# Pairwise bilinear products of 16 fields on 8 cores: the batch and the pairs are divided differently among the cores, and results are handled in blocks of one PSUM bank

### What is the reference?

```python
row_idx, col_idx = np.triu_indices(16, k=1)
p = emb_inputs[:, row_idx]                                  # [4096, 120, 256]
q = emb_inputs[:, col_idx]
out = jnp.einsum('bpe,pef->bpf', p, weight) * q + bias      # [4096, 120, 256]
```

### Which lines change?

A core takes 1,024 rows of the batch (four groups of rows) and 60 of the 120 pairs (two groups of pairs). The pairs are written in a core's local names of the fields, which differ between the two groups; the host sorts inputs and outputs accordingly. A pair has four blocks, each of one half of the output features and 512 of the rows. A block fills one PSUM bank, has 6 matmuls of 512 columns, one multiplication, one addition of bias and one store of 256 KB; there are 8 banks and 10 result slots of one block each. TensorE warms up with 8 matmuls of 512 columns in place of 19 of 256. ScalarE makes the hi parts of w and x, GpSimd the lo parts of w and of five blocks of x, VectorE the other lo parts of x (39 blocks). A field of x (1 MB) now goes into one of 5 slots that are used again. The dictionary SEVEN_FROM is empty, so FAST is false for every pair and only the branches of plain blocks run. The diff, cut:

```diff
...
-ROWS = BATCH // CORES
-HALVES = EMBED // P
...
+BATCH_GROUPS, PAIR_GROUPS = 4, 2
+ROWS = BATCH // BATCH_GROUPS
+COLS = ROWS // 2
+B, A, C, D = (range(4 * n, 4 * n + 4) for n in range(4))
+BLOCKS_OF_FIELDS = [(0, 1, 3, 2), (1, 3, 2, 0)]
+LOCAL = [[4 * block + n for block in blocks for n in range(4)] for blocks in BLOCKS_OF_FIELDS]
+PAIRS = [(B[i], B[j]) for i in range(4) for j in range(i + 1, 4)]
+PAIRS += [(tail, head) for head in [*A, *C[:2]] for tail in B]
+PAIRS += [(tail, head) for tail in B for head in C[2:]]
+PAIRS += [(tail, head) for tail in D for head in C]
+PAIRS += [(C[i], C[j]) for i in range(4) for j in range(i + 1, 4)]
...
+HALF = [0, 0, 1, 1]
+PART = [1, 0, 0, 1]
+W_AT = {(1, 0): 0, (0, 0): 1, (0, 1): 2, (1, 1): 3}
+ORDER = (1, 2, 0, 3)
...
+SEVEN_FROM = {}
+FAST = [SEVEN_FROM.get(tail, N) <= n for n, (tail, _) in enumerate(PAIRS)]
...
+RAW_SLOTS, SPLIT_SLOTS, X_SLOTS = 6, 4, 5
+RESULT_SLOTS, CORNER_SLOTS = 10, 4
+VECTOR_PAIRS = 2
+SUM_LEAD, HI_LEAD, LOAD_LEAD = 3, 2, 7
+X_SLOT = dict(zip([*B, *A, *C, *D], [0, 1, 2, 3, 4, 0, 1, 2, 3, 4, 0, 1, 2, 2, 2, 2]))
...
+X_LOADS = {3: [A[1]], 7: [A[2]], 10: [A[3]], 14: [C[0]], 18: [C[1]], 22: [C[2]], 25: [C[3]], 28: [D[0]],
+           36: [D[1]], 41: [D[2]], 45: [D[3]]}
...
+def multiplied_beside(n):
+    before = n - 1
+    made = []
...
+    else:
+        made += [(n, block) for block in ORDER[:-1]]
+    return made
...
+BANK, PREVIOUS = bank_tenants()
...
+        w_raw = sb("w_raw", [P, RAW_SLOTS, 2 * W_BLOCKS, P], F32)
+        w_hi = sb("w_hi", [P, SPLIT_SLOTS, SEVEN, P], F32R)
+        w_lo = sb("w_lo", [P, SPLIT_SLOTS, SEVEN, P], F32R)
+        x_raw = sb("x_raw", [P, X_SLOTS, 4, COLS], F32)
+        x_hi = sb("x_hi", [P, SPLIT_BLOCKS, COLS], F32R)
+        x_lo = sb("x_lo", [P, SPLIT_BLOCKS, COLS], F32R)
+        result = sb("result", [P, RESULT_SLOTS, COLS], F32)
...
+            def load_weights(n):
+                if n >= RAW_SLOTS:
+                    wait_w_lo(sp, n - RAW_SLOTS)
+                sp.dma_start(w_raw[:, n % RAW_SLOTS, 0:W_BLOCKS], weight[n]).then_inc(w_loaded[n % RAW_SLOTS], 16)
 
...
+                sp.dma_start(x_raw[:, slot], x[field]).then_inc(x_loaded[field], 16)
+            def store(n, what):
+                slot = result_slot(n, what)
+                sp.wait_ge(biased, MULTIPLIED_AT[n, what])
+                sp.dma_start(out[n, :, min(what, 3), columns(n, what)], result[:, slot, columns(n, what)]
                              ).then_inc(stored[slot], 16)
 
-            for k in range(HALVES):
-                sp.dma_start(x_raw[:, 0, k], x_first[k]).then_inc(first_field_loaded[k], 16)
-            for is_field, index in FIRST_LOADS:
-                load_field(index) if is_field else load_pair(index)
...
+            for k, m in enumerate(FIRST_X):
+                sp.dma_start(x_raw[:, 0, RAW_OF[m]], x[B[0], :, RAW_OF[m]]).then_inc(first_x_loaded[k], 16)
+            load_weights(1)
+            load_field(B[1])
+            load_weights(2)
             sp.dma_start(bias_sb[:], bias).then_inc(bias_loaded, 16)
-            for is_field, index in SECOND_LOADS:
-                load_field(index) if is_field else load_pair(index)
-            load(due for due in LOADS if due[0] < LOAD_LEAD)
-            for u, (n, halves, _) in enumerate(UNITS):
-                if halves.start == 0:
-                    load(due for due in LOADS if due[0] == n + LOAD_LEAD)
-                sp.wait_ge(biased, u + 1)
-                store(u)
+            load_field(B[2])
+            load_weights(3)
+            load_field(B[3])
+            load_weights(4)
+            load_weights(5)
+            load_field(A[0])
+            for n in range(N):
+                for at in ([6, 7] if n == 0 else [n + LOAD_LEAD]):
+                    if at < N:
+                        load_weights(at)
+                for field in X_LOADS.get(n, []):
+                    load_field(field)
+                for made in multiplied_beside(n):
+                    store(*made)
+                m = MULTIPLIED_AT[n, what] - 1
+                if m >= RESULT_SLOTS:
+                    dve.wait_ge(stored[m % RESULT_SLOTS], 16 * (m // RESULT_SLOTS))
+                cols = columns(n, what)
+                nc.vector.tensor_tensor(result[:, m % RESULT_SLOTS, cols], bank(n, what),
+                                        x_raw[:, X_SLOT[head], min(what, 3), cols], ALU.mult
+                                        ).then_inc(multiplied, 1)
...
+                        if n > 0:
+                            multiply(n - 1, ORDER[-1])
+                        multiply(n, ORDER[0])
...
+                    multiply(n, ORDER[1])
...
+                    multiply(n, ORDER[2])
...
+            def make_w_lo(n):
+                pool.wait_ge(w_hi_made, n - VECTOR_PAIRS + 1)
+                raw, split = w_parts(n)
+                nc.gpsimd.tensor_tensor(w_lo[:, n % SPLIT_SLOTS, split], w_raw[:, n % RAW_SLOTS, raw],
+                                        w_hi[:, n % SPLIT_SLOTS, split].bitcast(F32), ALU.subtract
+                                        ).then_inc(w_lo_made, 1)
...
+            def product(to, n, w_at, field, m, start, stop, cols=slice(0, COLS), onto=False):
+                slot, at = n % SPLIT_SLOTS, split_block(field, m)
+                for t, (w, xs) in enumerate([(w_lo, x_hi), (w_hi, x_lo), (w_hi, x_hi)]):
+                    done = nc.tensor.matmul(to, w[:, slot, w_at], xs[:, at, cols], start=start and t == 0,
+                                            stop=stop and t == 2,
+                                            skip_group_check=onto)
                 return done
 
-            for _ in range(WARM_UP):
-                nc.tensor.matmul(xw[:, PSUM_SLOTS - 1, 0, 0:WARM_COLUMNS], ones[:, 0:P], ones,
-                                 start=True, stop=True)
-            for k in range(HALVES):
-                first, last = k == 0, k == HALVES - 1
-                pe.wait_ge(first_x_hi_made, k + 1)
-                pe.wait_ge(w_hi_made, k + 1)
-                for half in range(HALVES):
-                    products(0, half, k, [(w_hi, x_hi)], first, False)
-                pe.wait_ge(vector_w_split, k + 1)
-                for half in range(HALVES):
-                    products(0, half, k, [(w_lo, x_hi)], False, False)
-                pe.wait_ge(first_x_split, k + 1)
-                for half in range(HALVES):
-                    done = products(0, half, k, [(w_hi, x_lo)], False, last)
-            done.then_inc(summed, 1)
-            for u, (n, halves, rows) in enumerate(ALL_UNITS[1:], 1):
-                row = WALK[n][0]
-                new_row = row > 0 and n == FIRST_AS_ROW[row] and halves.start == 0
-                if u >= PSUM_SLOTS:
-                    pe.wait_ge(multiplied, u - PSUM_SLOTS + 1)
-                if n in HEAD_PAIRS:
-                    pe.wait_ge(w_hi_made, W_PIECES_DONE[n])
-                    if new_row:
-                        pe.wait_ge(head_x_hi_made, row)
-                    for half in range(HALVES):
-                        for k in range(HALVES):
-                            products(u, half, k, [(w_hi, x_hi)], k == 0, False)
-                    wait_w_split(pe, n)
-                    for half in range(HALVES):
-                        for k in range(HALVES):
-                            products(u, half, k, [(w_lo, x_hi)], False, False)
-                    if new_row:
-                        pe.wait_ge(x_split, row)
-                    for half in range(HALVES):
-                        for k in range(HALVES):
-                            done = products(u, half, k, [(w_hi, x_lo)], False, k == HALVES - 1)
+            def plain_block(n, what):
+                tail, place = PAIRS[n][0], min(what, 3)
+                wait_bank(pe, n, what)
+                for k in range(2):
+                    m = X_AT[k, PART[place]]
+                    wait_x(tail, m)
+                    done = product(bank(n, what), n, W_AT[HALF[place], k], tail, m, k == 0, k == 1,
+                                   columns(n, what))
+                done.then_inc(block_summed, 1)
...
+                    if not late:
+                        plain_block(n - 1, ORDER[-1])
+                    wait_w_lo(pe, n)
+                    plain_block(n, ORDER[0])
...
+                    plain_block(n, ORDER[1])
+                    plain_block(n, ORDER[2])
...
+            def add_bias(n, what):
+                m, cols = MULTIPLIED_AT[n, what], columns(n, what)
+                half = HALF[min(what, 3)]
+                act.wait_ge(multiplied, m)
+                place = result[:, result_slot(n, what), cols]
+                nc.scalar.activation(place, place, ACT_IDENTITY, bias=bias_sb[:, n, half:half + 1]
+                                     ).then_inc(biased, 1)
...
+                if n + HI_LEAD < N:
+                    make_w_hi(n + HI_LEAD)
+                for field, m in X_HI.get(n, []):
```

(190 more changed lines are left out.)

552 lines of the change are left out of this document (344 added, 208 removed).

### What does the profiler show before the change?

The page is one execution under the profiler, slowest core; times in us unless marked ns, Lnnn a source line. Parts: engine busy times, 40 slices in busy tenths (PEclk is TensorE's granted clock), DMA queues, the critical chain, the costliest instruction groups (busy, mean ns, idle before and its releaser), DMA issues.

```text
span 339.3 us, 4704 instructions; the slowest of 8 cores (337.5 to 339.3 us)
## 1 busy us (share of the span) xinstructions
PE 331.6 (98%) x1471; PEld 273.4 (81%) x1471; DVE 212.9 (63%) x226; ACT 166.7 (49%) x251; POOL 147.6 (43%) x64
## 2 busy tenths in 40 slices
PE   6999999999999999999999999999999999999995
PEld 4788888888888888888888888888888888888884
DVE  2978766566585555556565555556576776768853
ACT  3176454544444455544445555444445554544553
POOL 0145445454444525344453535344344645365420
PEclk9999999999999999999999999999999999999999
DMA  6999999999999999999999999999999999998485
GB/s 173 298 327 338 298 344 295 354 275 357 301 329 328 311 327 321 326 321 319 313 323 299 349 312 333 322 317 329 328 297 327 283 316 277 294 283 303 178 258 178
DMA packets 30408, 103.19 MB, mean 304 GB/s; under 512 B 3376, under 2 KB 4144, under 8 KB 30384
## 3 DMA queue, kind: packets, MB, share of 16 engines
q1 hardware_dynamic: 29952, 102.57, 95.9%
q10 hardware_dynamic: 432, 0.33, 0.5%
HBM read 39.97 MB, written 62.91 MB: 303 GB/s over the span
## 4 chain that ended last, share of the span: by engine, by line
PE 96%; DMA 2%; DVE 1%; SPq 0%; issue 0%; DVEq 0%
PE xw L316 96%; DMA w_raw<-w_head 2%; SPq L190 0%; DVE w_lo L229 0%; DVE x_lo L234 0%; DVE w_hi L223 0%; DVE result L288 0%; DVE result L293 0%; DVEq L292 0%; DVEq L291 0%; DVEq L287 0%; DVEq L286 0%; DVEq L226 0%; DVEq L217 0%
## 5 line engine op out<-in xcount | busy, mean ns | idle before, releaser
L400 ACT ACTIVATE result<-result,bias_sb 128x512 f32<-128x512 f32 x239 | 160.2, 717 | 159.9 <-DVE result L265 156.2
L302 POOL TENSOR_TENSOR w_lo<-w_raw,w_hi 128x1024 fp32r<-128x1024 f32 (+1 forms) x60 | 147.4, 2456 | 176.5 <-DVE w_hi L223 176.5
L265 DVE TENSOR_TENSOR result<-xw,x_raw 128x1024 f32<-128x1024 f32 (+1 forms) x125 | 146.9, 1177 | 113.5 <-PE xw L316 107.2
L316 PE MATMUL xw<-x_hi,w_hi 128*128 128x512 f32 (+1 forms) x484 | 184.9, 388 | 2.0 <-DVE w_hi L223 1.1
L316 PE MATMUL xw<-x_hi,w_lo 128*128 128x512 f32 (+1 forms) x484 | 185.0, 388 | 0.4 <-DVE w_lo L229 0.4
L316 PE MATMUL xw<-x_lo,w_hi 128*128 128x512 f32 (+1 forms) x484 | 184.9, 388 | 0.0
L316 PEld LDWEIGHTS xw<-x_hi,w_hi 128*128 128x128 f32 x484 | 90.7, 188 | 21.3 <-issue 2.6
L316 PEld LDWEIGHTS xw<-x_hi,w_lo 128*128 128x128 f32 x484 | 90.8, 188 | 19.6 <-issue 1.1
L316 PEld LDWEIGHTS xw<-x_lo,w_hi 128*128 128x128 f32 x484 | 90.8, 188 | 18.8 <-issue 0.3
L223 DVE CAST w_hi<-w_raw 128x1024 fp32r<-128x1024 f32 (+2 forms) x65 | 43.1, 663 | 6.4 <-DMA w_raw<-w_first 6.4
L247 DVE TENSOR_TENSOR x_lo<-x_raw,x_hi 128x1024 fp32r<-128x1024 f32 x14 | 17.8, 1270 | 2.0 <-ACT x_hi L378 1.8
(11 more groups left out here) (5 smaller groups left out, 0.6 us busy)
## 6 DMA issues: line engine op xcount, KB each, us to landing
out<-result SPq DMA_DIRECT2D x114, 512.0 KB, 14.1
w_raw<-weight SPq DMA_DIRECT2D x56, 512.0 KB, 14.2
x_raw<-x SPq DMA_DIRECT2D x15, 512.0 KB, 15.0
out<-result SPq DMA_DIRECT2D x11, 256.0 KB, 3.7
w_raw<-w_head SPq DMA_DIRECT2D x7, 256.0 KB, 9.1
x_raw<-x_first SPq DMA_DIRECT2D x2, 256.0 KB, 4.4
w_raw<-w_first ACTq DMA_DIRECT2D x2, 128.0 KB, 5.0
out<-result SPq DMA_DIRECT2D x1, 128.0 KB, 3.2
```

Source lines behind the costliest of these rows:

```text
L265: nc.vector.tensor_tensor(result[:, u % RESULT_SLOTS, halves, rows], xw[:, u % PSUM_SLOTS, halves, rows], x_raw[:, j, halves, rows], ALU.m ...
L302: nc.gpsimd.tensor_tensor(w_lo[:, split, k], w_raw[:, raw, k], w_hi[:, split, k].bitcast(F32), ALU.subtract).then_inc(w_split, 1)
L316: done = nc.tensor.matmul(xw[:, u % PSUM_SLOTS, half, rows], w[:, n % WEIGHT_SLOTS, k, f], xs[:, row, k, rows], start=start and t == 0, st ...
L400: added = nc.scalar.activation(result[:, u % RESULT_SLOTS, half, rows], result[:, u % RESULT_SLOTS, half, rows], ACT_IDENTITY, bias=bias_s ...
```

### How fast was the old version?

| | |
|---|---|
| median of 3 runs | 340.29 us (340.21 to 343.56) |
| span of the profiled execution, slowest core | 339.3 us |
| spans of the 8 cores | 337.5 to 339.3 us |
| TensorE busy | 331.6 us (98%) |
| VectorE, ScalarE, GpSimd busy | 212.9, 166.7, 147.6 us |
| chain that ended last | PE 96%, DMA 2%, DVE 1% |
| mean granted TensorE clock, core 0 | 0.998 |
| moved by DMA | 103.19 MB (HBM read 39.97, written 62.91) |

### What was expected?

TensorE was taken to bound the kernel from first product to last: 323.6 us of matmuls plus 15.7 us of start, end and small gaps gave 339.3 us, plus new stalls. Predicted: 341 us, between 338 and 349.

### Did it help?

Slower: a run takes 8.5% more time than it did.

The kernel takes 371.38 us (median of 4 runs, 367.1 to 373.21) where the kernel before takes 340.71 us: 1.085 times as long, 95% interval 1.078 to 1.093. It is slower by 31 us, far outside the range of 338 to 349. The ratio and its interval are not those of the two medians: they leave out the run of 373.21 us, in which the cores of one die lagged at a lower clock.

What follows compares the result with a forecast made beforehand.

Steps and rivals of the forecast that it cites:

- TensorE's work unchanged: Matmuls on TensorE: the same 1,440 of 512 columns at 224.7 ns, 323.6 us before and after.
- VectorE about 190 us, ScalarE about 235: Busy times of both engines after the change: VectorE some 190 us against 213 before, ScalarE about 235; neither paces a block.
- Bytes fall from 103 to about 95 MB: DMA traffic of a core: weight reads fall by 15.7 MB, x reads rise by 8.4, about 95 MB in place of 103.
- The step that failed: DMA queue: about 95 MB need 290 GB/s, where the queue carried 317 at a share of 1.03.
- Small stores are harmless: Stores late in the old kernel, 256 KB in part, landed in 3.7 us; taken as speaking against a result of about 352 us.
- the late stretch: Late part of the kernel before: stores 256 KB in part, landing in 3.7 us at 339 GB/s per unit of DMA share.
- the slower side: The outcome that the whole kernel becomes slower by over 1%, chance 0.28.
- The strongest way to the slower side: 2 KB rows and 1 MB loads delay stores; VectorE waits for slots, TensorE for banks: about 352 us; slower by over 1%: 0.28.
- A stall or two of a microsecond, in the first 60 us: Early x loads of 1 MB with stores queued behind them: one or two new stalls of a microsecond expected.
- the start as before: First loads nearly the same, so the start was kept within the 15.7 us for start, end and small gaps.

### Why was the prediction wrong?

The forecast was no change, 341 us; measured were 371.4 us, 1.085 times the time before (1.078 to 1.093). The main cause is where the stores put their rows. A block's 128 rows of 2 KB stand 8 KB apart in the result, and the full DMA queue lands such stores slowly; VectorE then waits for result slots, and TensorE for VectorE. With the result laid out so that each block is one contiguous piece, and nothing else changed, the kernel took 348.0 and 350.2 us, where the one run of the new kernel with equally high clocks (0.98 or above) took 367.1: 17 to 19 us. Stores landed in 5.2 us in place of 9.1, and a core's VectorE waited 8 to 25 us for result slots, where it had waited 36 to 141.

Point by point:

- TensorE's work unchanged, 1,440 products of 224.7 ns: right. Where nothing stopped it and its clock was 1.00, 90 products took 20 us in the new kernel as in the old.
- VectorE about 190 us, ScalarE about 235, neither in the way by its own work: right (187.8 us, and for ScalarE 221.5, a little less than forecast).
- Bytes fall from 103 to about 95 MB, so the queue has more room: the bytes were right, the room was not. The step that failed set a need of 290 GB/s against the 317 GB/s that the queue had carried at a share of 1.03, as if that rate held for any stores of the same bytes. With rows 8 KB apart it fell to 274 GB/s at the same share. The need was too low as well: with contiguous stores and TensorE at its full pace, the eight cores moved 295 to 307 GB/s from 40 to 140 us.
- Small stores are harmless, as the late stretch showed 256 KB stores landing in 3.7 us: this was the evidence set against the slower side, and it did not bear on it. Those stores ran in a queue that was no longer full (share 0.75), and their rows stood 4 KB apart, not 8. The same stretch could tell of 2 KB rows, and on these it was nearly right: the old kernel with its units stored by halves took 342.35 us (1.005 times). It couldn't tell of rows 8 KB apart in a full queue.
- The strongest way to the slower side had the chain as it came: VectorE waits for result slots, TensorE for VectorE. Its time, 352 us, was too low, and its first reason, rows of 2 KB, was not the cause. Longer rows did not cure it: with rows of 4 KB, still 8 KB apart, the kernel took 356.6 us at best and 371.5 us at worst with no clock below 0.978; whether they help by some us is open. With rows of 4 KB and contiguous it took 351.9 us, no better than with 2 KB.
- "A stall or two of a microsecond, in the first 60 us", and the start as before: the place of the stalls was right, their size was not, and the start came out later. With contiguous stores of two blocks, the slowest core's span was 348.2 us against 339.3, and these 9 us lie before 40 us, by when it had made 44 products fewer than the old kernel's (9.9 us at 224.7 ns). The first product waits 3.3 us for ScalarE's hi part of x where it had waited 0.9, and the thirteenth starts 2.5 us later; the first store, behind the loads of 1 MB, takes 13.9 us to land, which stops TensorE for 5.0 us; and the products right after the stop, at a granted clock of 0.50, take 2.6 us more. Moving 1.5 MB of loads behind the first stores brought the kernel from 351.9 to 347.35 us. So the loads and the few result slots have a part of their own; some 7 us over the old kernel stayed even then.
- Not in the forecast at all: the granted clock. On four cores it stayed at 0.81 for about 160 us, and there TensorE made 78 products in 20 us in place of 90. On core 3 of the profiled run that is 98 products, 22 us, from 40 to 240 us. But it adds only some us to the kernel, as a run with all clocks at 0.98 or above still took 367.1 us. No run ties it to the layout of the stores: with contiguous blocks two of four runs had a die at 0.81 to 0.86 and took 394.9 and 395.4 us.

The old kernel was given the same form of stores alone (256 KB, 2 KB rows, 8 KB apart), and took 347.5 us beside 340.4: a loss of 7 us, where the new kernel loses 17 to 19 by the layout alone. That the new kernel's smaller slack (13.5 us of result slots in place of 18.9) and its bursts of 1 MB loads make the difference fits the waits, but no run took them apart. Why stores with rows that are apart land more slowly, and whether it is the distance or the time until the gaps are filled that counts, is open as well. The Trainium skill, page "DMA: Bandwidth & Descriptors", section "Latency and other measured facts", measures copies whose partitions' rows lie 512 KB to 8 MB apart, slower from 2 MB on, and advises to pad the distance or to lay tiles out contiguously; 8 KB is far below that, yet the second advice held here, by 17 to 19 us.

### What carries over to other kernels?

When a change cuts results into smaller blocks, ask where each store's rows land in memory, and give every block a contiguous piece of the output where the host can sort it; the bytes and the row length don't tell it. A queue that is full has no fixed rate: judge room by GB/s at a share near 1.0, and don't carry a landing time over from a stretch where the queue had room. Count for how many us the result slots hold at the pace of the new blocks, and put the first stores ahead of loads that aren't needed yet.

### What did the hardware show that was not expected?

- Same bytes, same rows, other addresses: 279 GB/s at a share of 0.99 against 302 at 0.93, from 40 to 140 us of core 0, at full clock in both; 274 at 1.03 against 306 at 0.95 on core 3, whose clock was 0.82 in the first.
- After the stop in the new kernel's profiled run, core 3 read a granted clock of 0.50 (1.2 GHz) from 34 to 36 us, as products began again; it was back at 1.00 by 40 us, and at 0.81 from 44 us on.
- In that run, cores 2, 3, 6 and 7 were granted 0.81, between the two levels of 1.2 and 2.4 GHz, for some 160 us, two cores of each die, while their neighbours ran at 1.00. The Trainium skill, page "TensorE: Matmul & The Clock Gate", Part 1, tells of a peak-current limit that takes a whole die to 13/16, 81.2%. The level agrees; the whole die does not, as only half of each die showed it here. In the two runs of 394.9 and 395.4 us with contiguous blocks all four cores of one die read a mean of 0.81 to 0.86, and there the whole die agrees.
- One chip granted about 0.82 to all cores: the kernel before took 390.4 us there. Stores of 512 KB with rows 8 KB apart then cost nothing that shows (1.0011, 0.9995 to 1.0026), while at full clock they cost 0.9% (1.0062 to 1.0123). A kernel near two limits must be compared at the same clock.
